# A macaron block whose feed-forwards compute, for each token, the shared expert and only its two chosen experts

## What was changed

Each feed-forward now has two parts. In the first, the shared expert runs over the 16 tiles in eight pairs, and its result is added to x; the router's two best experts of each token are found beside it. For each half (8 tiles) a prefix sum over tokens, by two small matmuls, gives every one of the 2048 (token, choice) rows of the half a place in a list that is sorted by expert, with each expert's part rounded up to whole tiles of 128 rows: 23 slots for a half. GpSimd writes the rows (width 260: the normed row times its share, and the row's number) with row-indexed DMAs to their places in DRAM, 16 of them for a half. The lists are first filled with an out-of-range row number, so that empty places are dropped later.

In the second part the 46 slots are read back in pairs and go through transposes, gate and up, silu, transpose and down with the weights of the slot's own expert, whose column is read from SBUF into a register of TensorE. GpSimd writes each slot's result rows by row number to another DRAM buffer, from which the two results of each token are read back and added to x. The two parts and the SSD layer follow one another in each engine's program; no step of one stands between those of the other any more. The splits of the SSD weights move from GpSimd to ScalarE and VectorE.

```diff
+T_ALL = 16
+TOPK = 2
+ROW = D + 4
+SPLIT = [[(0, 8), (8, 16)], [(0, 8), (8, 16)]]
+SHP = T_ALL // 2
+NOWHERE = 1 << 20
+def slots_of(b, f):
+    t0, t1 = SPLIT[f][b]
+    return TOPK * (t1 - t0) + E - 1
+def slot_pairs(f):
+    out = []
+    for b in range(len(SPLIT[f])):
+        n = slots_of(b, f)
+        out += [(b, k, min(2, n - k)) for k in range(0, n, 2)]
+    return out
+SLOTS = [slot_pairs(f) for f in range(2)]
...
+        sent = [[nc.dram_tensor(f"sent{f}{b}", [slots_of(b, f) * P, ROW], F32) for b in range(len(SPLIT[f]))] for f in range(2)]
+        back = [nc.dram_tensor(f"back{f}", [T * P * TOPK, D], F32) for f in range(2)]
...
+            def clear(f, b):
+                n = slots_of(b, f)
+                sp.wait_ge(const_done, 12)
+                sp.dma_start(sent[f][b][:].bitcast(U32).rearrange("(s p) d -> p s d", p=P),
+                             nowhere[:].unsqueeze(1).broadcast_to([P, n, ROW])).then_inc(cleared[f][b], 16)
...
+            def fetch(f, q):
+                b, k, n = SLOTS[f][q]
+                r = ring3(f, q) % 3
+                if k == 0:
+                    nt = SPLIT[f][b][1] - SPLIT[f][b][0]
+                    sp.wait_ge(scattered[f][b], 16 * TOPK * nt)
+                if q >= 3:
+                    sp.wait_ge(FFN[f].xT, SHP + q - 2)
+                    sp.wait_ge(FFN[f].xs_id, q - 2)
+                elif f:
+                    sp.wait_ge(FFN[0].xs_id, len(SLOTS[0]))
+                    sp.wait_ge(S.y_mm, T)
+                sp.dma_start(xs[:, r, 0:n, :], sent[f][b][:].rearrange("(s p) d -> p s d", p=P)[:, k:k + n, :]).then_inc(xs_in[r], 16)
+            def gather_back(f, t):
+                c = f * T + t
+                for b, (t0, t1) in enumerate(SPLIT[f]):
+                    if t == t0:
+                        wait_back(sp, f, b)
+                if t >= 2:
+                    sp.wait_ge(FFN[f].combined, t - 1)
+                elif f:
+                    sp.wait_ge(S.yT, T)
+                    sp.wait_ge(S.sumsq, T)
+                rows = back[f][:].rearrange("(t p k) d -> p t k d", p=P, k=TOPK)
+                sp.dma_start(yt[:, c % 2, :, :], rows[:, t, :, :]).then_inc(yt_in[c % 2], 16)
...
+            sp.dma_start(x[:, 0:G, :], u_v[:, 0:G, :]).then_inc(x_in[0], 16)
             load_chunk(sp, 0)
+            for i in range(1, NG):
+                sp.dma_start(x[:, G * i:G * i + G, :], u_v[:, G * i:G * i + G, :]).then_inc(x_in[i], 16)
+            for c in range(1, 3):
                 load_chunk(sp, c)
+            clear(0, 0)
+            for c in range(3, 1 + E):
+                load_chunk(sp, c)
+            clear(0, 1)
...
+            first_back = batch_end(0, 0) + 5
+            for q in range(len(SLOTS[0])):
+                fetch(0, q)
+                if 4 <= q < 4 + len(chunks) - LATE - NSLOT:
+                    load_chunk(sp, LATE + NSLOT + q - 4)
+                if q >= first_back and q - first_back < SPLIT[0][0][1]:
+                    gather_back(0, q - first_back)
+            for t in range(min(len(SLOTS[0]) - first_back, SPLIT[0][0][1]), T):
+                gather_back(0, t)
+            clear(1, 0)
+            clear(1, 1)
+            for q in range(len(SLOTS[1])):
+                fetch(1, q)
+                if q >= first_back and q - first_back < SPLIT[1][0][1]:
+                    gather_back(1, q - first_back)
+                    if q > first_back + 1:
+                        store(q - first_back - 2)
...
+            def send(f, b, j):
+                F = FFN[f]
+                t = SPLIT[f][b][0] + j
+                if j == 0:
+                    pool.wait_ge(cleared[f][b], 16)
+                    pool.wait_ge(F.ids, 1)
+                pool.wait_ge(F.pos, b + 1)
+                pool.wait_ge(F.stage, TOPK * (t + 1))
+                for k in range(TOPK):
+                    src = stage[:, t % 8, :] if k == 0 else xn[:, t, :]
+                    pool.indirect_dma_start(out=sent[f][b][:], out_offset=bass.IndirectOffsetOnAxis(ap=pos[:, b, j, k:k + 1], axis=0),
+                                            in_=src, in_offset=None).then_inc(scattered[f][b], 16)
+            def give_back(f, q):
+                F = FFN[f]
+                b, k, n = SLOTS[f][q]
+                pool.wait_ge(F.evac, q + 1)
+                pool.wait_ge(F.xs_id, q + 1)
+                r = ring3(f, q) % 3
+                for j in range(n):
+                    pool.indirect_dma_start(out=back[f][:], out_offset=bass.IndirectOffsetOnAxis(ap=xs_id[:, q % 8, j:j + 1], axis=0),
+                                            in_=ys[:, r, j, :], in_offset=None, bounds_check=T * P * TOPK - 1,
+                                            oob_is_err=False).then_inc(ys_out[r], 16)
+            def send_and_return(f):
+                n0 = batch_end(f, 0) + 1
+                for j in range(8):
+                    send(f, 0, j)
+                for j in range(5):
+                    send(f, 1, j)
+                for q in range(len(SLOTS[f])):
+                    give_back(f, q)
+                    if q < 3:
+                        send(f, 1, 5 + q)
...
+            def stage_rows(f, b, j):
+                F = FFN[f]
+                t = SPLIT[f][b][0] + j
+                dve.wait_ge(F.prob, b + 1)
+                if b and j == 0:
+                    dve.wait_ge(scattered[f][0], 16 * TOPK * 8)
+                if j == 0:
+                    dve.wait_ge(F.xT, SHP // 2 * (b + 1))
+                if f == 0 and b == 0 and j == 0:
+                    dve.wait_ge(consts_in, 6)
+                dve.tensor_copy(stage[:, t % 8, D:D + 1].bitcast(U32), row_id[:, t, 0:1])
+                dve.tensor_scalar(stage[:, t % 8, 0:D], xn[:, t, 0:D], prob[:, b, j, 0:1], None, ALU.mult).then_inc(F.stage, 1)
+                dve.tensor_scalar(xn[:, t, 0:D], xn[:, t, 0:D], prob[:, b, j, 1:2], None, ALU.mult).then_inc(F.stage, 1)
+            def combine(f, t):
+                F = FFN[f]
+                c = f * T + t
+                dve.wait_ge(yt_in[c % 2], 16 * (c // 2 + 1))
+                dve.wait_ge(F.shared, SHP)
+                if t:
+                    dve.wait_ge(F.combined, t)
+                dve.tensor_tensor(x[:, t, :], x[:, t, :], yt[:, c % 2, 0, :], ALU.add).then_inc(F.stats, 1)
+                dve.wait_ge(F.stats, 2 * T + t + 1)
+                dve.tensor_tensor(x[:, t, :], x[:, t, :], yt[:, c % 2, 1, :], ALU.add).then_inc(F.combined, 1)
+            def shared_steps(f):
+                F = FFN[f]
+                ln_stats(F, 0)
+                if f:
+                    dve.wait_ge(S.xtok, T)
+                    dve.wait_ge(S.carry, T // 2)
+                    dve.wait_ge(S.sumsq, T)
+                    dve.wait_ge(S.yz, T)
+                dve.wait_ge(consts_in, 6)
+                dve.tensor_copy(xn[:, :, D:D + 1].bitcast(U32), row_id[:, :, 1:2]).then_inc(F.ids, 1)
+                ln_normal(F, 0)
+                ln_stats(F, 1)
+                x_lo(F, 0)
+                if f == 0:
+                    split_lo(0)
+                ln_normal(F, 1)
+                x_lo(F, 1)
+                ln_stats(F, 2)
+                for i in range(SHP + 2):
+                    if f == 0 and i < E:
+                        split_lo(i + 1)
+                    if i < SHP:
+                        hidden(F, i)
+                    if i == 3:
+                        rank(F, 0)
+                    if i == 7:
+                        rank(F, 1)
+                    if 1 <= i <= SHP:
+                        h_lo(F, i - 1)
+                    if i in (4, SHP):
+                        place(F, i // 4 - 1)
+                    if i in (1, 3):
+                        ln_normal(F, (i + 3) // 2)
+                    if i == 1:
+                        ln_stats(F, 3)
+                    if i + 2 < SHP:
+                        x_lo(F, i + 2)
+                    if i >= 2:
+                        add_shared(F, i - 2)
+                    if i == 5:
+                        for j in range(4):
+                            stage_rows(f, 0, j)
+                    if i == 6:
+                        for j in range(4, 8):
+                            stage_rows(f, 0, j)
+                for j in range(8):
+                    stage_rows(f, 1, j)
...
+            def gate_up(F, i, of):
+                n = pair_size(F, i)
+                pe.wait_ge(F.xlo, i + 1)
+                if i >= 2:
+                    pe.wait_ge(F.hidden, i - 1)
+                for j in range(n):
+                    w = CG + E if i < SHP else CG
+                    c0 = 0 if i < SHP else j * CG
+                    cols = slice(0, w) if i < SHP else bass.ds(of[j] + CG + E, CG)
+                    for k in range(KD):
+                        ins = product(bank[gate_up_bank(i, j)][:, c0:c0 + w], (xTh[:, i % 2, j, k, :], xTl[:, i % 2, j, k, :]),
+                                      (w1h[:, k, cols], w1l[:, k, cols]), k == 0, k == KD - 1)
```

(194 more changed lines are left out.)

729 lines of the change are left out of this document (301 added, 428 removed).

## The computation

```python
x = x + 0.5 * ffn(layernorm(x))
x = x + ssd(layernorm(x))
x = x + 0.5 * ffn(layernorm(x))

# ffn: D = 256, I = 128, E = 8 experts, K = 2 of them for each token
shared = silu(x @ shared_gate_w) * (x @ shared_up_w) @ shared_down_w
top_val, top_idx = top_k(x @ router_w, K)
probs = zeros(T, E).set(top_idx, sigmoid(top_val))
xin = probs.T[:, :, None] * x[None]
gate, up = split(einsum('etd,edf->etf', xin, gate_up_w))
out = shared + einsum('eti,eid->etd', silu(gate) * up, down_w).sum(axis=0)
```

## Where the time went without the edit

| | before |
|---|---|
| time, median of 3 runs | 576.73 us |
| span of the profiled execution (its own time: 569.23 us) | 569.1 us |
| TensorE (PE) busy | 532.5 us, 94% |
| VectorE (DVE) busy | 428.6 us, 75% |
| ScalarE (ACT) busy | 289.9 us, 51% |
| GpSimd (POOL) busy | 169.0 us, 30% |
| chain that ended last | PE 78%, DVE 13%, issue 4%, ACT 2% |
| HBM read, written | 7.38 MB, 2.10 MB |

### Its profile

One profiled execution on the slowest core, in us unless ns is written; L12 is line 12 of the kernel. 1 busy time (PEld: TensorE's weight loads), 2 busy tenths in 40 slices (PEclk: granted clock), 3 DMA queues, 4 the chain that ended last, 5 costly groups with the idle time before them and its releaser, 6 DMA issues.

```text
span 569.1 us, 13780 instructions
## 1 busy us (share of the span) xinstructions
PE 532.5 (94%) x4032; PEld 497.8 (87%) x4032; DVE 428.6 (75%) x1402; ACT 289.9 (51%) x882; POOL 169.0 (30%) x184
## 2 busy tenths in 40 slices
PE   2999999999999978799799998988999999999997
PEld 2999999999898867588678877768999999999997
DVE  5967767767977767989998998864776776777673
ACT  4544444444446474666476675333444444444443
POOL 5621222000110215369558659850000000000000
PEclk9999999999999988899999999986999999999999
DMA  8800000000000000000000000000000000000000
GB/s 257 263 2 2 1 0 1 0 0 0 1 2 1 1 1 1 0 2 2 0 2 1 1 2 2 1 0 2 11 10 12 18 9 9 18 9 9 11 20 20
DMA packets 11578, 10.01 MB, mean 18 GB/s; under 512 B 2192, under 2 KB 11536, under 8 KB 11536
## 3 DMA queue, kind: packets, MB, share of 16 engines
q1 hardware_dynamic: 11104, 9.35, 5.2%
q10 hardware_dynamic: 432, 0.14, 0.1%
HBM read 7.38 MB, written 2.10 MB: 17 GB/s over the span
## 4 chain that ended last, share of the span: by engine, by line
PE 78%; DVE 13%; issue 4%; ACT 2%; DMA 1%; SPq 1%; DVEq 1%; ACTq 0%
PE bank L1125 21%; PE bank L1127 20%; PE bank L1126 20%; PE bank L1154 5%; PE bank L1322 4%; DVE M L963 3%; PE bank L1337 1%; PE bank L1313 1%; PE bank L1135 1%; DVE dtq L888 1%; DVE gxn L852 1%; DVE bc L933 1%; PE bank L1306 1%; DMA x<-u_dram 1%; DVE xc L933 1%
## 5 line engine op out<-in xcount | busy, mean ns | idle before, releaser
L458 ACT ACTIVATE M<-bank,prob 128x128 f32<-128x128 f32 x256 | 94.2, 368 | 153.1 <-PE bank L1127 136.3
L1125 PE MATMUL bank<-w1h,turned_hi 128*128 128x256 f32 (+1 forms) x576 | 168.2, 292 | 2.3 <-DVE w1l L711 2.3
L1127 PE MATMUL bank<-w1h,turned_lo 128*128 128x256 f32 (+1 forms) x576 | 164.6, 286 | 0.0
L1126 PE MATMUL bank<-w1l,turned_hi 128*128 128x256 f32 (+1 forms) x576 | 162.7, 282 | 0.0
L746 DVE SCALAR_TENSOR_TENSOR M<-bank,prob,M 128x128 f32<-128x128 f32 x256 | 89.4, 349 | 75.8 <-ACT M L458 74.3
L1125 PEld LDWEIGHTS bank<-w1h,turned_hi 128*128 128x128 f32 x576 | 110.7, 192 | 4.1 <-DVE turned_lo L733 2.2
L1126 PEld LDWEIGHTS bank<-w1l,turned_hi 128*128 128x128 f32 x576 | 110.7, 192 | 0.2
L1127 PEld LDWEIGHTS bank<-w1h,turned_lo 128*128 128x128 f32 x576 | 110.3, 191 | 0.0
L1125 PE MATMUL bank<-w2h,turned_hi 128*128 128x256 f32 x288 | 105.2, 365 | 2.1 <-DVE turned_lo L751 2.0
L305 POOL TENSOR_TENSOR rstd<-ve,half_neg 128x1 f32<-128x1 f32 x32 | 18.0, 563 | 262.2 <-DVE ve L721 262.2
L1154 PE MATMUL bank<-ident,M 128*128 128x128 f32 x288 | 78.8, 274 | 4.3 <-DVE turned_lo L751 2.4
(11 more groups left out here) (155 smaller groups left out, 1007.6 us busy)
## 6 DMA issues: line engine op xcount, KB each, us to landing
out_dram<-x SPq DMA_DIRECT2D x16, 128.0 KB, 1.7
x<-u_dram SPq DMA_DIRECT2D x3, 512.0 KB, 5.5
xc<-wg_up_dram SPq DMA_DIRECT2D x4, 256.0 KB, 4.5
zs<-wg_up_dram SPq DMA_DIRECT2D x4, 256.0 KB, 5.0
xc<-w_in_t_dram SPq DMA_DIRECT2D x3, 264.0 KB, 6.7
xc<-w_down_dram SPq DMA_DIRECT2D x4, 128.0 KB, 4.9
zs<-w_down_dram SPq DMA_DIRECT2D x4, 128.0 KB, 5.4
x<-u_dram SPq DMA_DIRECT2D x1, 384.0 KB, 4.5
```

The costliest lines, as they stand in the source:

```text
L458: act.activation(sil[:, r % 3, :], bank[1 + r % 3][:, 0:I], ACT.Silu, scale=prob[:, s, e:e + 1]).then_inc(F.silu, 1)
L1125: pe.matmul(out_ap, lhs[0], rhs[0], start=first, stop=False)
L1126: pe.matmul(out_ap, lhs[0], rhs[1], start=False, stop=False)
L1127: return pe.matmul(out_ap, lhs[1], rhs[0], start=False, stop=last)
```

## Expected

TensorE was taken to bound both feed-forwards. 569 us less 172 of its work, plus 64 (shared part), 40 (returns), 25 (lost overlap) and 5 (fills) gave 531; 17 for GpSimd and register reads made 548, 8 in 10 between 505 and 605.

## Timing with the edit

Run time went up by 8.3%.

The changed kernel takes 625.77 us (median of 4 runs, 618.57 to 631.54) against 574.08 us for the kernel before (4 runs, 569.23 to 576.88): the ratio is 1.083, with a 95% interval of 1.072 to 1.094. Runs of either kernel fall into a faster and a slower state, and the ratios in this document take the faster ones alone, while the medians take all. The changed kernel is slower, where 548 us and a faster kernel were forecast.

A forecast was written before the change was run, and what follows sets the result against it.

The forecast's parts named there:

- its term for the slots: Second part of each feed-forward: 46 slots of 12 matmuls each, at TensorE's rate of 1.4 us a slot.
- TensorE's saving: Both feed-forwards: 62 steps of 1.4 us (87 us) replace 144 steps (173 us), 86 us less TensorE work in each.
- The shared part as VectorE's, and the scatter behind it: Ahead of the slots: VectorE needs about 55 us where TensorE has 23, so about 32 us lost per feed-forward.
- The return through DRAM: End of each feed-forward: scatter, 8 reads two deep at 1.7 us and more, then additions, about 20 us.
- The lost overlap with the SSD layer: Overlap of the SSD layer's first group and the second feed-forward's start is gone, about 25 us once.
- GpSimd, named as the strongest danger: Slots: a row-indexed DMA takes 1.5 us of GpSimd, which sets their pace, 93 us instead of 65; time about 605 us.
- The bare sum before allowances: Whole kernel: 531 us, before 17 us added for GpSimd's row-indexed DMAs and TensorE's register reads.

## Afterwards

### Why the prediction was wrong

**Main cause: a circle of waits that the prediction did not see.** Each feed-forward works on 46 slots (tiles of 128 rows sorted by expert), fetched from DRAM in pairs. In the last eight slot pairs SyncE's queue holds, in turn, a fetch of slots and a read-back of returned rows. The read-back waits for VectorE's addition of an earlier tile; VectorE's program makes that addition only after it has split the newest fetched pair; and the next fetch stands behind the read-back. One pair passes in each round of 6.5 us in the first feed-forward and 8.1 us in the second, where TensorE needs 2.78. The seven steps from pair 16 to pair 23 take 46.0 and 50.5 us for 19.5 each, 57.5 us more in all, and the kernel is 52 us slower than before. Of the 57.5 us the circle's own rounds, five in each feed-forward, lose 44. The two steps ahead of them lose the other 14: there a fetch stands behind the first read-back, which waits about 11 us for the last returned rows of the first half, and TensorE starts again at half its clock.

With each read-back issued one pair later, and nothing else changed, the kernel took 579.9 us for 625.8; two pairs later it took 568.0 us, ratio 0.981 to the kernel before (0.973 to 0.988); with no read-back between the fetches the seven steps took 19.4 us and the kernel 562.2 us in a single run and 572.0 us as the median of four others. With SyncE left alone and VectorE's addition moved ahead of the new pair, the kernel took 608.6 us, and its seven steps 16 us less in the two feed-forwards together. So both ends of the circle are shown.

The step of the prediction that failed is its term for the slots: 46 slots at TensorE's own pace of 1.4 us, 64 us for each feed-forward and 129 for both. The slots took 101 and 105 us, 206 for both. The term priced them by work alone, and the order in which one queue carries two streams was never followed round.

**TensorE's saving: right.** It was forecast that 62 steps take the place of 144, with 86 us less work in each feed-forward, at 1.4 us a step. Where nothing holds TensorE, a slot pair takes 2.78 us, 1.39 for a slot, with the weights chosen by a register. That the sum of its busy time fell by only 110.6 us and not by 172 has to do, in part, with the clock: the granted clock is 0.79 and 0.77 of full speed in the two stretches that wait, and 0.50 in the scatter's stretch from 60 to 75 us, where TensorE is busy for 4.6 us, for 1.00 in the full stretches before. Half speed is the 1.2 GHz level and full speed the 2.4 GHz level, and a matmul of 256 columns takes 0.21 us at the one and 0.12 at the other. Here the low clock follows the waits: with all read-backs after the last slot the same matmuls of the stretch ran at 1.00, and TensorE's busy time for the same 2592 matmuls of the kernel was 391.4 us and not 421.9. How the other 31 us of the 61 divide, no run shows. The Trainium skill says in "TensorE: Matmul & The Clock Gate", What's actually happening, that throttled is the default state and activity releases it. The trace agrees, with 0.50 where TensorE had little to do and 1.00 where it was busy throughout.

**The shared part as VectorE's, and the scatter behind it: right in kind and size.** The forecast had about 55 us of VectorE's work until the first slot. It was 62 us in the second feed-forward (425 to 487) and 72 in the first, which also loads weights and fills the lists. That is 134 us, for 137 in the sum, which held beside the 55 us twice 5 us for the fills and 22 us that the two feed-forwards of the kernel before (368 us) have over their steps (173 us each).

**The return through DRAM: right in kind, too small.** Forecast: 20 us in each feed-forward. From the last slot's down product it was about 24 us in the first (173.5 to 197.7) and 30 us in the second (591.4 to 621.4), 14 us more in all. A read-back lands in 2.8 us at the median, for the 1.7 us that was read from the output's stores.

**The lost overlap with the SSD layer: right.** Forecast 25 us; the stretch between the two feed-forwards grew from 201 us (187 to 388) to 227 us (198 to 425).

**GpSimd, named as the strongest danger: a real cost, but not the cause.** A row-indexed DMA keeps GpSimd busy for 0.96 to 1.00 us and the next starts 0.30 us later, 1.27 to 1.29 us apiece, nearer to the 1.5 us of the warning than to the 1 us that was allowed for. That makes 2.6 us a pair, just under TensorE's 2.78. What GpSimd costs is the scatter in series ahead of the first slot: with the second choice's rows left out, 16 row-indexed DMAs fewer in each feed-forward, the first fetch came 9.0 us earlier and the kernel took 583.9 us, with the seven waiting steps nearly as slow as before (42.3 and 48.5 us). The slots' 101 and 105 us in each feed-forward lie near the 93 us of the warning, but they came by another way, which the warning did not name. GpSimd has a part in the 14 us ahead of the circle: the last of the first half's 23 returns is issued at 122.4 us in the first feed-forward and 535.6 us in the second, behind returns that follow one another without a pause, and the first read-back waits for it. How much of the 14 us a faster GpSimd would save, no run shows. The Trainium skill gives about 1 us to the first byte for a DMA whose descriptors GpSimd makes, in "DMA: Bandwidth & Descriptors", Latency and other measured facts. The trace has GpSimd busy for about as long with each such DMA; that it is the same microsecond, no run shows.

**The account.** The bare sum before allowances was 531 us and left 305 us for the two feed-forwards: 137 ahead of the first slots, 129 for the slots and 40 for the return. They took 394: 134, 206 and 54. So 77 of the 89 us more are the slots', and 14 the return's. Of the slots' 77 us, some 57 are the seven steps in each feed-forward (44 the circle, 14 the two steps ahead of it), about 9 the first 16 pairs of each (31 slots in 47.8 and 47.2 us, for 43 at TensorE's pace), and about 11 the way from pair 23's transposes to its down product, 7.4 and 6.9 us where the sum had 1.4 for the slot. Without the 57 us the kernel would have come to about 568 us, an estimate from the two times, and the runs with the read-backs at least two pairs later came to 562 to 572: still above the forecast of 548, and level with the kernel before or 2% ahead of it. So the experts that no token chose were worth about 170 us of TensorE time by the forecast's steps, and 160 to 170 of them went into VectorE's serial part, the scatter, the slower start and end of the slots, the return and the lost overlap even in the good order.

### What to carry to other kernels

When one queue carries two streams, follow each wait in it round until it comes back: if a transfer waits for an engine, and that engine's program waits for the transfer behind, the latency of every link is paid once for each item, however little each costs. Such a circle shows in the profile as a stage in which no engine is busy for long and in the chain of waits as a pattern that repeats with a fixed period; one more item between the two streams is the cheapest test, and here it was most of the cure: 46 us for one pair, 58 for two. Leaving out work that an engine does at full pace has to pay for what the sorting puts in series, so price the serial parts (here 62 to 72 us ahead of the first slot and 24 to 30 us behind the last) before the work.

### What the runs showed of the hardware

A row-indexed DMA of 128 rows of about 1 KB holds GpSimd for 0.96 to 1.00 us in most cases, and 1.27 to 1.29 us pass from one to the next. The changed kernel's timeline (start us, length us, engine, line, what):

```profile
113.35 0.98 POOL L474 DMA_INDIRECT back<-dtxD,xs_id  x1 [0.30 <-DVE xs_id L936]
114.64 0.99 POOL L474 DMA_INDIRECT back<-dtxD,xs_id  x1 [0.31 <-issue]
115.93 0.98 POOL L474 DMA_INDIRECT back<-dtxD,xs_id  x1 [0.30 <-ACT dtxD L652]
```

Matmuls whose moving operand is addressed by a register run at the same pace as those with fixed addresses: 24 matmuls of a slot pair in 2.78 us, 0.116 us each, for 0.117 before. In the chain of the changed kernel a fetch of 260 KB lands in 3.0 to 3.3 us where SyncE issues a read-back just ahead of it, and in 3.8 to 4.1 us where it issues a read-back and a store; that the store is the reason was not tried by itself.
